# Sums of two blocks in one visit to TensorE's column tiles, with the register loads moved and one branch for both blocks

## The chip, the cores and the metric

The kernel runs on one core of a Trainium2 chip. The metric is the device time of one execution in microseconds (us), the median of several runs. Three runs of the kernel before took 2050.99 to 2051.27 us, median 2051.13.

## What is computed

A graph layer with 2500 nodes and 82500 edges, 256 features each, all in float32:

```python
h = relu(layernorm(x))
e = relu(edge_attr @ We1 + be1) @ We2 + be2          # 82500 x 256 -> 512 -> 256
msg = relu(h[src] + e)
out_h = segment_sum(msg, dst, num_segments=2500)      # dst is sorted
out = x + relu(((1 + eps) * h + out_h) @ Wn1 + bn1) @ Wn2 + bn2
```

The list of edges is sorted by its destination `dst`, so the edges of a small block hit few, neighbouring nodes.

## The kernel before

**Tiling.** The edges are cut into 162 blocks of 512 (`BLOCKS`, the last holds fewer). A block goes through these stages, each on the engine named, with semaphores between them:

- TR (VectorE, L699): transposes the block's features into `eT`; E_HI (ScalarE, L558) and E_LO (VectorE, L707) split it into a rounded part and a rest, since the products are made of three reduced-precision matmuls.
- M1 (TensorE, L430 to L432): the first edge layer, 24 matmuls of 512 columns into three PSUM banks `psH`. It waits for E_LO of its own block (`elo_done`).
- HIDDEN (ScalarE, L567 and L571) and HID_LO (VectorE, L724): bias, ReLU and the split of the hidden values, in four chunks. `hid` has two buffers, so ScalarE's third chunk waits for VectorE's first.
- M2 (TensorE, L445 to L447): the second edge layer, 48 matmuls of 256 columns into `psM`.
- MSG (VectorE, L732, then MSG_REST, L743, two instructions) and MSG_HI (ScalarE, L578): adds the gathered node rows `hg` and splits the messages into three bf16 pieces. Between the two instructions of MSG_REST stands a wait (L742).
- SEL (VectorE, L774): a 0/1 matrix that says which of 32 nodes (a window) each edge belongs to.
- AGG (TensorE, L458): the sum over the edges. 16 small matmuls with 32 columns of weights, placed side by side on the four column tiles of the array, into the bank `psA`.
- ADD (VectorE, L778 and twice L787): sums the three pieces into `summed` and adds it to two neighbouring windows of the accumulator `acc`.
- AGGX and ADDX: the same for further windows, if a block needs them. Both engines read how many there are (`more`) from the table `win_row` into a register; for that `value_load` is used, on TensorE at L464, on VectorE in `windows` at L760 and L761, which loads two values.

**Order.** The order on each engine is written out by hand, in a loop over pairs of blocks (79 passes on TensorE). TensorE's half pass for block b is M1(b), AGG(b - 2), M2(b - 1), AGGX(b - 2), where AGG begins with the register load. VectorE's `iteration(b)` (L901 to L910) is TR(b + 1), windows(b - 2), HID_LO(b), ADD(b - 2), E_LO(b + 1), SEL(b - 1), MSG(b - 1), ADDX(b - 2), with u = 0 for even b and u = 1 for odd b; its loop branch (L927) stands ahead of u = 0. ScalarE's is HIDDEN(b), E_HI(b + 1), MSG_HI(b - 1). SyncE loads the edge features when TR has freed their buffer, GpSimd gathers the node rows with indirect DMAs when MSG has freed `hg`.

Each engine has a sequencer that handles register instructions, branches and some waits in program order, and hands the other instructions to the engine.

Of the kernel before, what the change touches and what calls it, by code (L numbers as in the profile page):

```python
# [38 lines left out]
ALU = mybir.AluOpType  # L39
ACT = mybir.ActivationFunctionType  # L40
AX = mybir.AxisListType
# [5 lines left out]
P = 128  # L47
# [5 lines left out]
J = EB // P  # L53
Q = 32
# [3 lines left out]
BLOCKS = -(-EDGES // EB)  # L58
# [5 lines left out]
NW = WIN * P // Q  # L64
FQ = F // (P // Q)
PIECES = 3
# [9 lines left out]
def gnn_program(nc, x, src, dst, edge, We1, be1, We2, be2, Wn1, bn1, Wn2, bn2, eps, out):  # L76
    assert SKIP * SL == JL * P - LEFT and WIN % J == 0 and BLOCKS % 2 == 0 and JL <= 2 and BLOCKS > P and EB == 4 * P
    ctx = ExitStack()
    with ctx:
        def sb(name, shape, dt=F32):  # L80
            return ctx.enter_context(nc.sbuf_tensor(name, shape, dt))

        def bank(name, shape):
            return ctx.enter_context(nc.psum_tensor(name, shape, F32))
# [40 lines left out]
        part_id = sb("part_id", [P, 1])  # L125
        part_i = sb("part_i", [P, 1], I32)
        part_q = sb("part_q", [P, 1])
        summed = sb("summed", [P, FQ])
        ident = sb("ident", [P, P])
        dst_i = sb("dst_i", [P, 2, EB], I32)  # L130
        dst_f = sb("dst_f", [P, 2, EB])
# [10 lines left out]
        win_row = sb("win_row", [P, 4 * BLOCKS], I32)  # L142
# [19 lines left out]
        psT = [bank(f"psT{k}", [P, EB]) for k in range(KF)]  # L162
        psH = [bank(f"psH{i}", [P, EB]) for i in range(3)]
        psM = [bank(f"psM{q}", [P, 2, F]) for q in range(2)]
        psA = bank("psA", [P, PIECES, FQ])
        H_BANK = [0, 1, 2, 0]
        src_banks = [psM[q][:, :, :].rearrange("p a b -> p (a b)") for q in range(2)]
        dst_banks = [psT[k][:, :] for k in range(KF)]
# [53 lines left out]
        added = sem("added")  # L222
# [182 lines left out]
        def _(pe):  # L405
# [27 lines left out]
                                                start=False, stop=(k == KF - 1))  # L433
                    last.then_inc(m1_done, 1)

            def M2(b, par, kind, first=False, sets=J):
                hi, lo = w2[kind]
                pe.wait_ge(hlo_done, 4 * b + 4)
                for j in range(sets):
                    if j % 2 == 0 and not first:  # L440
                        pe.wait_ge(pre_done, 2 * b - 1 + j // 2)
                    ps = psM[j // 2][:, j % 2, :]
                    c = slice(j * P, (j + 1) * P)
                    for k in range(KH):
                        nc.tensor.matmul(ps, hid_hi[par][:, k, c], hi[:, k, :], start=(k == 0), stop=False)  # L445
                        nc.tensor.matmul(ps, hid_hi[par][:, k, c], lo[:, k, :], start=False, stop=False)  # L446
                        last = nc.tensor.matmul(ps, hid_lo[par][:, k, c], hi[:, k, :],  # L447
                                                start=False, stop=(k == KH - 1))
                    last.then_inc(m2_done, 1 if j + 1 < sets else 1 + J - sets)

            extra = pe.alloc_register("pe_further_windows")
            pe.reg_mov(extra, 0)

            def sum_window(par, s, sets):

                for j in range(sets):
                    for t in range(P // Q):
                        last = nc.tensor.matmul(psA[t * Q:(t + 1) * Q, :, :], s[:, j, :],  # L458
                                                msg_top[par][:, j, :, t * FQ:(t + 1) * FQ],
                                                start=(j == 0), stop=(j == sets - 1), tile_position=(0, t * Q))  # L460
                return last

            def AGG(b, par, first=False, sets=J):
                more = pe.value_load(win_row[0:1, bass.ds(4 * b + 1, 1)], min_val=0, max_val=NW - 1)  # L464
                before = pe.snap(extra, min_val=0, max_val=BLOCKS * NW)
                pe.wait_ge(mlo_done, 2 * b + 2)
                pe.wait_ge(sel_done, b + 1)

                if not first:
                    pe.wait_ge(added, b)  # L470
                    pe.wait_ge(addedx, before + 1)
                sum_window(par, sel[par], sets).then_inc(agg_done, 1)
                return before, more

            def AGGX(b, par, state, sets=J):

                before, more = state
                with pe.If(more > 0):
                    with pe.Fori(1, more + 1) as w:
                        pe.wait_ge(added, b + 1)  # L480
                        pe.wait_ge(selx_done, before + w)
                        pe.wait_ge(addedx, before + w)
                        sum_window(par, sel_x, sets).then_inc(aggx_done, 1)
                pe.reg_add(extra, extra, more)
# [10 lines left out]
            M1(2, 0, "e")  # L495
            M2(1, 1, "e")
            pe.wait_ge(wrow_in, 16)
            state = AGG(0, 0, first=True)
            AGGX(0, 0, state)

            with pe.Fori(0, LOOP) as i:
                for u in range(2):
                    b = 2 * i + 3 + u
                    M1(b, 1 - u, "e")
                    state = AGG(b - 2, 1 - u)
                    M2(b - 1, u, "e")
                    AGGX(b - 2, 1 - u, state)
            b = BLOCKS - 1
            M1(b, 1, "e", sets=JL)
            state = AGG(b - 2, 1)  # L510
            M2(b - 1, 0, "e")
            AGGX(b - 2, 1, state)
            M2(b, 1, "e", sets=JL)
            for par, sets in ((0, J), (1, JL)):
                state = AGG(b - 1 + par, par, sets=sets)
                AGGX(b - 1 + par, par, state, sets)

            pe.wait_ge(wlo_done, 3)
            for g in range(GROUPS + 1):
# [146 lines left out]
        def _(dve):  # L666
# [88 lines left out]
            def window(w):  # L755

                return acc[:, bass.ds(w, 1), :].rearrange("p o f -> p (o f)")

            def windows(b):
                w_first = dve.value_load(win_row[0:1, bass.ds(4 * b, 1)], min_val=0, max_val=NW - 1)  # L760
                more = dve.value_load(win_row[0:1, bass.ds(4 * b + 1, 1)], min_val=0, max_val=NW - 1)  # L761
                return w_first, more

            further = dve.alloc_register("dve_further_window")

            def window_at(w_first, k, last=NW - 1):

# [5 lines left out]
                    dve.wait_ge(agg_done, b - 1)  # L773
                nc.vector.tensor_tensor(sel[par][:, :, :], ids, wanted(b), ALU.is_equal).then_inc(sel_done, 1)  # L774

            def sum_pieces():

                return nc.vector.tensor_reduce(summed[:, :], psA[:, :, :].rearrange("p c f -> p f c"), AX.X, ALU.add)  # L778

            def ADD(b, w):  # L780
                w_first, _ = w
                w_next = window_at(w_first, 1, NW)
                dve.wait_ge(agg_done, b + 1)
                sum_pieces().then_inc(sum_done, 1)
                dve.wait_ge(sum_done, b + 1)
                for w, mask in ((w_first, in_first), (w_next, in_next)):
                    last = nc.vector.scalar_tensor_tensor(window(w), summed[:, :], mask[:, bass.ds(b, 1)], window(w),  # L787
                                                          ALU.mult, ALU.add)
                last.then_inc(added, 1)

            def ADDX(b, w):

                w_first, more = w
                with dve.If(more > 0):
                    before = dve.snap(extra, min_val=0, max_val=BLOCKS * NW)

                    def select(k):

                        nc.vector.scalar_tensor_tensor(sel_x[:, :, :], ids, first_id[:, bass.ds(k, 1)], wanted(b),
                                                       ALU.add, ALU.is_equal).then_inc(selx_done, 1)  # L800

                    select(1)
                    with dve.Fori(1, more + 1) as k:
                        dve.wait_ge(aggx_done, before + k)
                        sum_pieces().then_inc(sumx_done, 1)
                        dve.wait_ge(sumx_done, before + k)
                        w = window_at(w_first, k)
                        nc.vector.tensor_tensor(window(w), summed[:, :], window(w), ALU.add).then_inc(addedx, 1)
                        with dve.If(more > k):

                            select(k + 1)
                dve.reg_add(extra, extra, more)
# [88 lines left out]
            def iteration(b, half, u):  # L901

                TR(b + 1, half + u, 1 - u)
                w = windows(b - 2)
                HID_LO(b, u)
                ADD(b - 2, w)
                E_LO(b + 1, 1 - u)
                SEL(b - 1, 1 - u)
                MSG(b - 1, half - 1 + u, 1 - u)
                ADDX(b - 2, w)  # L910

            TR(3, 1, 1)
            HID_LO(2, 0, chunks=(0, 1))
# [4 lines left out]
            w = windows(0)  # L918
            E_LO(3, 1)
            dve.wait_ge(acc_zero, 1)  # L920
            ADD(0, w)
            SEL(1, 1, first=True)
            MSG(1, 0, 1)
            ADDX(0, w)
            iteration(3, 1, 1)

            with dve.Fori(0, LOOP - 1) as i:  # L927
# [4 lines left out]

            w = windows(b - 2)
            HID_LO(b, 1, sets=JL)
            ADD(b - 2, w)
            SEL(b - 1, 0)
            SEL(b, 1)
            next_w = windows(b - 1)
# [4 lines left out]
                nc.vector.tensor_tensor(acc[:, c, :], acc[:, c, :], h_own[:, c, :], ALU.add).then_inc(own_added, 1)  # L943
            MSG(b - 1, b // 2, 0)
            dve.wait_ge(own_added, GROUPS)
            ADDX(b - 2, w)
            dve.wait_ge(mhi_done, 2 * b)

            dve.wait_ge(m2_done, J * b + J)
# [2 lines left out]
                                    ).then_inc(pre_done, 2)  # L952
            dve.wait_ge(mhi_done, 2 * b + 2)
            MSG_REST(b, 1, JL)
            ADD(b - 1, next_w)
            ADDX(b - 1, next_w)
            w_lo(2, e_in[0], KF, *w1["n"])
            w = windows(b)
            ADD(b, w)
            ADDX(b, w)  # L960
            n_all = dve.snap(extra, min_val=0, max_val=BLOCKS * NW)
            dve.wait_ge(added, BLOCKS)
            dve.wait_ge(addedx, n_all + 1)
# [48 lines left out]
```

## Time and profile before

| | |
|---|---|
| median of 3 runs | 2051.13 us |
| the profiled execution, own time | 2054.36 us |
| its span | 2052.5 us |
| TensorE busy | 2001.4 us (98%) |
| VectorE busy | 1636.1 us (80%) |
| ScalarE busy | 1220.3 us (59%) |
| GpSimd busy | 849.3 us (41%) |
| granted TensorE clock, mean | 0.991 |

Busy time counts the work of an engine, not its register, branch and wait instructions. PE is TensorE's matmuls and PEld its weight loads, which run beside them; DVE is VectorE, ACT ScalarE, POOL GpSimd, SP SyncE. L430 is line 430 of the kernel. A name with a q behind it (DVEq, PEldq) is the engine's sequencer. A matmul's end is modelled, so rows of neighbouring matmuls overlap; their starts say more than their durations.

### The profile page before, as it was taken

The page shows a single profiled execution, that of the slowest core. Times are in us where ns is not written, and L with a number is a line of the kernel's source. Part 1 is how long each engine was busy: PE and PEld are TensorE (multiplying, and loading weights), DVE is VectorE, ACT ScalarE, POOL GpSimd, SP SyncE. Part 2 cuts the span into 40 slices and gives each one's busy share as a digit, 9 for nine tenths or more (in the row PEclk, how much of TensorE's full clock was granted, in tenths as well). Part 3 has the DMA queues.
Part 4 walks back from the last instruction along what each step waited for, and adds up shares of the span by engine and source line. Part 5 has one row for each costly group of instructions (what it writes and reads, how often), then busy time and mean ns, then how long its engine had stood idle before and what let it go on. Part 6 is the DMA issues. An engine that isn't in the chain of part 4 may idle for free.

```text
span 2052.5 us, 45934 instructions
## 1 busy us (share of the span) xinstructions
PE 2001.4 (98%) x14584; PEld 1742.2 (85%) x14585; DVE 1636.1 (80%) x2412; ACT 1220.3 (59%) x1847; POOL 849.3 (41%) x828
## 2 busy tenths in 40 slices
PE   4899999999999999999999999999999999999969
PEld 4788888888888888888888888888888888888858
DVE  8887888888788788878878878888887887888775
ACT  4665665665666566566566656656656665665643
POOL 4544443444444444344344444434444444443410
PEclk9999999999999999999999999999999999999989
DMA  7455554444444444434444444444444444444222
GB/s 172 114 107 100 97 103 88 82 91 93 82 87 94 85 84 92 89 82 88 96 82 87 94 85 84 91 90 82 88 96 82 86 93 87 84 91 91 64 62 80
DMA packets 396737, 186.03 MB, mean 91 GB/s; under 512 B 363684, under 2 KB 375024, under 8 KB 396722
## 3 DMA queue, kind: packets, MB, share of 16 engines
q1 hardware_dynamic: 362962, 99.03, 26.6%
q0 software_dynamic: 31104, 84.98, 17.3%
q10 hardware_dynamic: 2656, 1.84, 0.4%
q8 instruction: 8, 0.13, 0.0%
q14 instruction: 7, 0.06, 0.0%
HBM read 177.95 MB, written 5.19 MB: 89 GB/s over the span
## 4 chain that ended last, share of the span: by engine, by line
PE 95%; DVE 2%; DMA 1%; SPq 1%; issue 1%; ACT 0%; POOL 0%; ACTq 0%; DVEq 0%; POOLq 0%
PE psM L445 17%; PE psM L446 15%; PE psM L447 15%; PE psH L430 15%; PE psH L432 15%; PE psH L431 15%; PE psA L458 4%; DVE xh L862 1%; DMA xh<-in_x_dram 0%; SPq L275 0%; DMA h_rows<-h_sb 0%; DVE acc L943 0%; DMA hg<-h_rows,idx_now 0%; SPq L268 0%; POOL hg L368 0%
## 5 line engine op out<-in xcount | busy, mean ns | idle before, releaser
L368 POOL DMA_INDIRECT hg<-h_rows,idx_now x648 | 796.9, 1230 | 281.5 <-issue 153.9
L445 PE MATMUL psM<-w2e_hi,hid_hi 128*128 128x256 f32 x2580 | 741.3, 287 | 2.6 <-DVE pre L732 2.6
L447 PE MATMUL psM<-w2e_hi,hid_lo 128*128 128x256 f32 x2580 | 724.5, 281 | 0.0
L446 PE MATMUL psM<-w2e_lo,hid_hi 128*128 128x256 f32 x2580 | 724.4, 281 | 0.0
L430 PE MATMUL psH<-eT_hi,w1e_hi 128*128 128x512 f32 x1296 | 516.2, 398 | 17.0 <-DVE eT_lo L707 13.9
L571 ACT ACTIVATE hid<-psH,b1e 128x512 f32<-128x512 f32 x648 | 442.7, 683 | 149.2 <-DVE hid_lo L724 149.2
L578 ACT ACTIVATE msg<-pre 128x512 f32<-128x512 f32 x322 | 203.4, 632 | 548.9 <-DVE pre L732 548.9
L724 DVE TENSOR_TENSOR hid_lo<-hid,hid_hi 128x512 fp32r<-128x512 f32 x664 | 439.5, 682 | 106.5 <-ACT hid L571 105.9
L431 PE MATMUL psH<-eT_lo,w1e_hi 128*128 128x512 f32 x1296 | 514.3, 397 | 0.0
L432 PE MATMUL psH<-eT_hi,w1e_lo 128*128 128x512 f32 x1296 | 513.8, 396 | 0.0
L445 PEld LDWEIGHTS psM<-w2e_hi,hid_hi 128*128 128x128 f32 x2580 | 487.0, 189 | 29.6 <-issue 29.5
L743 DVE TENSOR_TENSOR msg<-msg 128x1024 f32<-128x1024 f32 x324 | 395.4, 1220 | 141.1 <-ACT msg L578 123.6
L446 PEld LDWEIGHTS psM<-w2e_lo,hid_hi 128*128 128x128 f32 x2580 | 487.4, 189 | 0.0
L447 PEld LDWEIGHTS psM<-w2e_hi,hid_lo 128*128 128x128 f32 x2580 | 486.5, 189 | 0.0
L567 ACT ACTIVATE hid_hi<-psH,b1e 128x512 fp32r<-128x512 f32 x648 | 444.2, 685 | 58.1 <-PE psH L432 5.6
L362 POOL COPY idx_now<-src_col 128x4 int32 (+1 forms) x162 | 30.1, 186 | 812.5 <-DVE pre L732 802.7
L732 DVE TENSOR_TENSOR pre<-psM,hg 128x512 f32<-128x512 f32 x322 | 220.7, 686 | 108.5 <-PE psM L447 106.7
L430 PEld LDWEIGHTS psH<-eT_hi,w1e_hi 128*128 128x128 f32 x1296 | 245.3, 189 | 70.9 <-DVE eT_lo L707 13.8
L432 PEld LDWEIGHTS psH<-eT_hi,w1e_lo 128*128 128x128 f32 x1296 | 245.4, 189 | 60.1
L431 PEld LDWEIGHTS psH<-eT_lo,w1e_hi 128*128 128x128 f32 x1296 | 245.7, 190 | 52.0
L707 DVE TENSOR_TENSOR eT_lo<-eT,eT_hi 128x1024 fp32r<-128x1024 f32 x167 | 203.3, 1217 | 5.8 <-ACT eT_hi L558 5.8
L699 DVE STREAM_TRANSPOSE eT<-e_in 128x1024 f32<-128x1024 f32 x162 | 200.5, 1238 | 0.8 <-DMA e_in<-in_edge_attr_dram 0.8
(97 smaller groups left out, 838.2 us busy)
## 6 DMA issues: line engine op xcount, KB each, us to landing
e_in<-in_edge_attr_dram SPq DMA_DIRECT2D x644, 128.0 KB, 4.1
hg<-h_rows,idx_now POOLq DMA_INDIRECT x648
h_rows<-h_sb SPq DMA_DIRECT2D x5, 512.0 KB, 2.9
h_sb<-xh SPq DMA_DIRECT2D x16, 160.0 KB, 4.8
out_dram<-pre SPq DMA_DIRECT2D x9, 256.0 KB, 2.1
xh<-in_x_dram SPq DMA_DIRECT2D x4, 512.0 KB, 7.4
hg<-in_x_dram SPq DMA_DIRECT2D x4, 512.0 KB, 4.2
hg<-in_L_gnn_We_dram ACTq DMA_DIRECT2D x4, 128.0 KB, 2.7
```

The source lines that it names most:

```text
L368: pool.indirect_dma_start(out=hg[par][:, j, :], out_offset=None, in_=htab, in_offset=bass.IndirectOffsetOnAxis(ap=idx_now[par][:, j:j + 1] ...
L430: nc.tensor.matmul(ps, hi[:, k, c], eT_hi[par][:, k, 0:n], start=(k == 0), stop=False)
L431: nc.tensor.matmul(ps, hi[:, k, c], eT_lo[par][:, k, 0:n], start=False, stop=False)
L432: last = nc.tensor.matmul(ps, lo[:, k, c], eT_hi[par][:, k, 0:n], start=False, stop=(k == KF - 1))
L445: nc.tensor.matmul(ps, hid_hi[par][:, k, c], hi[:, k, :], start=(k == 0), stop=False)
L446: nc.tensor.matmul(ps, hid_hi[par][:, k, c], lo[:, k, :], start=False, stop=False)
L447: last = nc.tensor.matmul(ps, hid_lo[par][:, k, c], hi[:, k, :], start=False, stop=(k == KH - 1))
L567: nc.scalar.activation(hid_hi[par][:, m, 0:n], psH[H_BANK[m]][:, 0:n], ACT.Relu, bias=b1[kind][:, m:m + 1])
L571: nc.scalar.activation(hid[:, m % 2, 0:n], psH[H_BANK[m]][:, 0:n], ACT.Relu, bias=b1[kind][:, m:m + 1]).then_inc(hfull_done, 1)
L724: nc.vector.tensor_tensor(hid_lo[par][:, m, 0:n], hid[:, m % 2, 0:n], hid_hi[par][:, m, 0:n].bitcast(F32), ALU.subtract).then_inc(hlo_done, 1)
L732: nc.vector.tensor_tensor(pre[q][:, :, :], psM[q][:, :, :], hg[par][:, 2 * q:2 * q + 2, :], ALU.add).then_inc(pre_done, 1)
L743: nc.vector.tensor_tensor(m[:, 0:sets, c + 1, :], m[:, 0:sets, c, :], top[:, 0:sets, c, :], ALU.subtract).then_inc(done, 2)
```

## The change

The sums of two blocks (AGG) are made one behind the other, once per pair of blocks, after the pair's second M1. For that `psA` has two banks (one is a bank of `psT`, used before only at the start) and `summed` two buffers. On TensorE the register loads of both blocks (`further`) and the running count (`so_far`) stand ahead of the pair's second M1, and one branch for both blocks' AGGX, taken if either has further windows, stands inside M2 behind its first quarter. On VectorE only the iterations with u = 0 have ADD and ADDX, now for two blocks: four register loads behind TR, both ADDs behind HID_LO, then one branch for both ADDX, and then E_LO. The second and later ADDs wait for the one before (`added`). At the end of the program the same calls get the new arguments, with the register load moved ahead of the last M1.

```diff
--- before.py
+++ after.py
@@ -125,7 +125,7 @@
         part_id = sb("part_id", [P, 1])
         part_i = sb("part_i", [P, 1], I32)
         part_q = sb("part_q", [P, 1])
-        summed = sb("summed", [P, FQ])
+        summed = [sb(f"summed{i}", [P, FQ]) for i in range(2)]
         ident = sb("ident", [P, P])
         dst_i = sb("dst_i", [P, 2, EB], I32)
         dst_f = sb("dst_f", [P, 2, EB])
@@ -162,7 +162,7 @@
         psT = [bank(f"psT{k}", [P, EB]) for k in range(KF)]
         psH = [bank(f"psH{i}", [P, EB]) for i in range(3)]
         psM = [bank(f"psM{q}", [P, 2, F]) for q in range(2)]
-        psA = bank("psA", [P, PIECES, FQ])
+        psA = [psT[1][:, 0:PIECES * FQ].rearrange("p (c f) -> p c f", c=PIECES), bank("psA", [P, PIECES, FQ])]
         H_BANK = [0, 1, 2, 0]
         src_banks = [psM[q][:, :, :].rearrange("p a b -> p (a b)") for q in range(2)]
         dst_banks = [psT[k][:, :] for k in range(KF)]
@@ -433,7 +433,7 @@
                                                 start=False, stop=(k == KF - 1))
                     last.then_inc(m1_done, 1)
 
-            def M2(b, par, kind, first=False, sets=J):
+            def M2(b, par, kind, first=False, sets=J, after_one=None):
                 hi, lo = w2[kind]
                 pe.wait_ge(hlo_done, 4 * b + 4)
                 for j in range(sets):
@@ -447,6 +447,8 @@
                         last = nc.tensor.matmul(ps, hid_lo[par][:, k, c], hi[:, k, :],
                                                 start=False, stop=(k == KH - 1))
                     last.then_inc(m2_done, 1 if j + 1 < sets else 1 + J - sets)
+                    if j == 0 and after_one is not None:
+                        after_one()
 
             extra = pe.alloc_register("pe_further_windows")
             pe.reg_mov(extra, 0)
@@ -455,26 +457,32 @@
 
                 for j in range(sets):
                     for t in range(P // Q):
-                        last = nc.tensor.matmul(psA[t * Q:(t + 1) * Q, :, :], s[:, j, :],
+                        last = nc.tensor.matmul(psA[par][t * Q:(t + 1) * Q, :, :], s[:, j, :],
                                                 msg_top[par][:, j, :, t * FQ:(t + 1) * FQ],
                                                 start=(j == 0), stop=(j == sets - 1), tile_position=(0, t * Q))
                 return last
 
-            def AGG(b, par, first=False, sets=J):
-                more = pe.value_load(win_row[0:1, bass.ds(4 * b + 1, 1)], min_val=0, max_val=NW - 1)
-                before = pe.snap(extra, min_val=0, max_val=BLOCKS * NW)
+            def further(b):
+
+                return pe.value_load(win_row[0:1, bass.ds(4 * b + 1, 1)], min_val=0, max_val=NW - 1)
+
+            def so_far():
+
+                return pe.snap(extra, min_val=0, max_val=BLOCKS * NW)
+
+            def AGG(b, par, before=None, sets=J):
                 pe.wait_ge(mlo_done, 2 * b + 2)
                 pe.wait_ge(sel_done, b + 1)
 
-                if not first:
-                    pe.wait_ge(added, b)
+                if before is not None:
+
+                    pe.wait_ge(added, b - 1)
                     pe.wait_ge(addedx, before + 1)
                 sum_window(par, sel[par], sets).then_inc(agg_done, 1)
-                return before, more
-
-            def AGGX(b, par, state, sets=J):
-
-                before, more = state
+
+            def AGGX(b, par, more, sets=J):
+
+                before = so_far()
                 with pe.If(more > 0):
                     with pe.Fori(1, more + 1) as w:
                         pe.wait_ge(added, b + 1)
@@ -495,25 +503,40 @@
             M1(2, 0, "e")
             M2(1, 1, "e")
             pe.wait_ge(wrow_in, 16)
-            state = AGG(0, 0, first=True)
-            AGGX(0, 0, state)
-
+            more = further(0)
+            AGG(0, 0)
+            AGGX(0, 0, more)
+
+            any_more = pe.alloc_register("pe_any_further_window")
             with pe.Fori(0, LOOP) as i:
-                for u in range(2):
-                    b = 2 * i + 3 + u
-                    M1(b, 1 - u, "e")
-                    state = AGG(b - 2, 1 - u)
-                    M2(b - 1, u, "e")
-                    AGGX(b - 2, 1 - u, state)
+                b = 2 * i + 3
+                M1(b, 1, "e")
+                M2(b - 1, 0, "e")
+                more_1, more_0, before = further(b - 2), further(b - 1), so_far()
+                pe.reg_add(any_more, more_1, more_0)
+                pair_more = pe.snap(any_more, min_val=0, max_val=2 * NW)
+                M1(b + 1, 0, "e")
+                AGG(b - 2, 1, before)
+                AGG(b - 1, 0, before)
+
+                def rest():
+
+                    with pe.If(pair_more > 0):
+                        AGGX(b - 2, 1, more_1)
+                        AGGX(b - 1, 0, more_0)
+
+                M2(b, 1, "e", after_one=rest)
             b = BLOCKS - 1
+            more, before = further(b - 2), so_far()
             M1(b, 1, "e", sets=JL)
-            state = AGG(b - 2, 1)
+            AGG(b - 2, 1, before)
             M2(b - 1, 0, "e")
-            AGGX(b - 2, 1, state)
+            AGGX(b - 2, 1, more)
             M2(b, 1, "e", sets=JL)
             for par, sets in ((0, J), (1, JL)):
-                state = AGG(b - 1 + par, par, sets=sets)
-                AGGX(b - 1 + par, par, state, sets)
+                more, before = further(b - 1 + par), so_far()
+                AGG(b - 1 + par, par, before, sets)
+                AGGX(b - 1 + par, par, more, sets)
 
             pe.wait_ge(wlo_done, 3)
             for g in range(GROUPS + 1):
@@ -762,6 +785,7 @@
                 return w_first, more
 
             further = dve.alloc_register("dve_further_window")
+            any_more = dve.alloc_register("dve_any_further_window")
 
             def window_at(w_first, k, last=NW - 1):
 
@@ -773,22 +797,25 @@
                     dve.wait_ge(agg_done, b - 1)
                 nc.vector.tensor_tensor(sel[par][:, :, :], ids, wanted(b), ALU.is_equal).then_inc(sel_done, 1)
 
-            def sum_pieces():
-
-                return nc.vector.tensor_reduce(summed[:, :], psA[:, :, :].rearrange("p c f -> p f c"), AX.X, ALU.add)
-
-            def ADD(b, w):
+            def sum_pieces(par):
+
+                return nc.vector.tensor_reduce(summed[par][:, :], psA[par][:, :, :].rearrange("p c f -> p f c"),
+                                               AX.X, ALU.add)
+
+            def ADD(b, par, w, first=False):
                 w_first, _ = w
                 w_next = window_at(w_first, 1, NW)
                 dve.wait_ge(agg_done, b + 1)
-                sum_pieces().then_inc(sum_done, 1)
+                sum_pieces(par).then_inc(sum_done, 1)
                 dve.wait_ge(sum_done, b + 1)
+                if not first:
+                    dve.wait_ge(added, b)
                 for w, mask in ((w_first, in_first), (w_next, in_next)):
-                    last = nc.vector.scalar_tensor_tensor(window(w), summed[:, :], mask[:, bass.ds(b, 1)], window(w),
+                    last = nc.vector.scalar_tensor_tensor(window(w), summed[par][:, :], mask[:, bass.ds(b, 1)], window(w),
                                                           ALU.mult, ALU.add)
                 last.then_inc(added, 1)
 
-            def ADDX(b, w):
+            def ADDX(b, par, w):
 
                 w_first, more = w
                 with dve.If(more > 0):
@@ -802,10 +829,10 @@
                     select(1)
                     with dve.Fori(1, more + 1) as k:
                         dve.wait_ge(aggx_done, before + k)
-                        sum_pieces().then_inc(sumx_done, 1)
+                        sum_pieces(par).then_inc(sumx_done, 1)
                         dve.wait_ge(sumx_done, before + k)
                         w = window_at(w_first, k)
-                        nc.vector.tensor_tensor(window(w), summed[:, :], window(w), ALU.add).then_inc(addedx, 1)
+                        nc.vector.tensor_tensor(window(w), summed[par][:, :], window(w), ALU.add).then_inc(addedx, 1)
                         with dve.If(more > k):
 
                             select(k + 1)
@@ -901,13 +928,20 @@
             def iteration(b, half, u):
 
                 TR(b + 1, half + u, 1 - u)
-                w = windows(b - 2)
+                if u == 0:
+                    w_1 = windows(b - 3)
+                    w_0 = windows(b - 2)
                 HID_LO(b, u)
-                ADD(b - 2, w)
+                if u == 0:
+                    ADD(b - 3, 1, w_1)
+                    ADD(b - 2, 0, w_0)
+                    dve.reg_add(any_more, w_1[1], w_0[1])
+                    with dve.If(dve.snap(any_more, min_val=0, max_val=2 * NW) > 0):
+                        ADDX(b - 3, 1, w_1)
+                        ADDX(b - 2, 0, w_0)
                 E_LO(b + 1, 1 - u)
                 SEL(b - 1, 1 - u)
                 MSG(b - 1, half - 1 + u, 1 - u)
-                ADDX(b - 2, w)
 
             TR(3, 1, 1)
             HID_LO(2, 0, chunks=(0, 1))
@@ -918,10 +952,10 @@
...
-            ADD(0, w)
+            ADD(0, 0, w, first=True)
...
```

## Rows read from the trace of the kernel before

**Rows 1.** The page, part 1: busy us (share of span) x instructions

```profile
PE 2001.4 (98%) x14584; PEld 1742.2 (85%) x14585; DVE 1636.1 (80%) x2412; ACT 1220.3 (59%) x1847; POOL 849.3 (41%) x828
```

**Rows 2.** Waits of TensorE: us in total, times, longest

```profile
PE psH L430 <- DVE eT_lo L707: 19.9, 4, 8.0
...
PE psA L458 <- DVE msg L743: 2.2, 1, 2.2
PE psH L430 <- issue: 0.4, 1, 0.4
```

**Rows 3.** Stretches: us, busy (x) of PE, PEld, DVE, ACT, POOL, PEclk, DMA, GB/s

```profile
1000.00:1023.94 23.94, 23.94 (x178) 20.86 (x178) 19.30 (x29) 14.64 (x23) 10.22 (x10) 1.00 0.41 86
```

**Rows 4.** Timeline, one half pass on TensorE: start, us, engine, what

```profile
1020.46 0.40 PE L432 MATMUL psH<-eT_hi,w1e_lo 128*128 128x512 f32 x1
1020.79 0.53 PE L458 MATMUL psA<-msg,sel 128*32 128x192 bf16 x16
...
1021.47 0.28 PE L446 MATMUL psM<-w2e_lo,hid_hi 128*128 128x256 f32 x1
...
1027.05 0.40 PE L430 MATMUL psH<-eT_hi,w1e_hi 128*128 128x512 f32 x1
...
1020.78 0.29 PEld L458 LDWEIGHTS psA<-msg,sel 128*32 128x32 bf16 x16 [0.36 <-issue]
```

**Rows 5.** Groups by line and form, TensorE: xcount, busy us, mean ns, idle before

```profile
L458 PE MATMUL psA<-msg,sel 128*32 128x192 bf16 x2580 | 85.6, 251 | 4.6 <-DVE acc L787 2.4 <-DVE msg L743 2.2
```

**Rows 6.** Timeline of VectorE in the same half

```profile
1019.21 1.24 DVE L699 STREAM_TRANSPOSE eT<-e_in 128x1024 f32<-128x1024 f32 x1
1020.45 1.29 DVE L724 TENSOR_TENSOR hid_lo<-hid,hid_hi 128x512 fp32r<-128x512 f32 x2
...
1023.66 0.35 DVE L778 TENSOR_REDUCE summed<-psA 128x64 f32<-128x192 f32 x1
...
1024.58 1.22 DVE L707 TENSOR_TENSOR eT_lo<-eT,eT_hi 128x1024 fp32r<-128x1024 f32 x1
```

**Rows 7.** Timeline of ScalarE in the same half

```profile
1021.18 0.69 ACT L571 ACTIVATE hid<-psH,b1e 128x512 f32<-128x512 f32 x1 [1.00 <-DVE hid_lo L724]
```

**Rows 8.** Lines of TensorE's sequencer, 1024 to 1031: ns min/median/max, first, last start

```profile
L478 PEldq COMPARE_BRANCH  x1: 208/208/208, 1024.9 to 1024.9; - x1
...
L464 PEldq FUSED_REGOPS  x2: 75/113/151, 1030.0 to 1030.5; - x2
...
L465 PEldq FUSED_REGOPS  x1: 56/56/56, 1030.8 to 1030.8; - x1
```

**Rows 9.** Lines of VectorE's sequencer, 1016 to 1021, in order of time

```profile
L742 DVEq EVENT_SEMAPHORE  x1: 21/21/21, 1018.0 to 1018.0; - x1
...
L794 DVEq COMPARE_BRANCH  x1: 56/56/56, 1018.1 to 1018.1; - x1
...
L927 DVEq COMPARE_BRANCH  x1: 56/56/56, 1018.4 to 1018.4; - x1
...
L760 DVEq FUSED_REGOPS  x2: 82/136/190, 1018.8 to 1019.2; - x2
...
L720 DVEq FUSED_REGOPS  x1: 65/65/65, 1020.3 to 1020.3; - x1
```

**Rows 10.** Timelines of VectorE and TensorE where M1 waits for E_LO

```profile
53.58 1.22 DVE L707 TENSOR_TENSOR eT_lo<-eT,eT_hi 128x1024 fp32r<-128x1024 f32 x1 [0.24 <-ACT eT_hi L558]
...
54.86 0.79 PE L430 MATMUL psH<-eT_hi,w1e_hi 128*128 128x512 f32 x1 [5.12 <-DVE eT_lo L707]
```

**Rows 11.** Timeline of TensorE at two waits, and the stretches around them

```profile
65.04 0.36 PE L445 MATMUL psM<-w2e_hi,hid_hi 128*128 128x256 f32 x1 [1.47 <-DVE pre L732]
...
1963.01 0.48 PE L430 MATMUL psH<-eT_hi,w1e_hi 128*128 128x128 f32 x1 [2.61 <-ACT hid L571]
...
60.00:70.00 10.00, 8.53 (x55) 7.44 (x55) 5.95 (x9) 8.06 (x11) 7.20 (x9) 0.95 0.63 132
1950.00:1970.00 20.00, 17.39 (x138) 15.96 (x138) 14.88 (x27) 9.59 (x19) 8.43 (x9) 0.83 0.40 106
```

## What is predicted, before the kernel ran

> **What bounds the kernel now.** I read the engine shares first, then TensorE's waits, then one half of the loop in the timelines of TensorE, VectorE and ScalarE, and last the lines of the register instructions. TensorE is busy 98% of the span and VectorE 80% [rows 1]. TensorE's waits add up to some 47 us in 12 places, the start and the end of the program; between them is nothing [rows 2], and two blocks take 23.94 us in which TensorE is busy all the time [rows 3]. So a change gains only what it takes off TensorE's own stream, and it loses whatever it makes TensorE wait.
>
> What TensorE's stream loses today is the visit to the column tiles. Around one visit [rows 4] the last matmul of the first layer starts at 1020.46 and the second of M2 at 1021.47, 1.01 us apart. Without the visit it would be one matmul of 512 columns (0.235) and one of 256 (0.12), so a visit costs 0.65 us. The 16 small matmuls together take 0.53 and one of them 0.25 [rows 4, 5], so they start within 0.28 us, four at a time: three steps of 0.093. Their own stream is 4 x 0.093 = 0.37, and the other 0.28 is the price of getting in and out.
>
> The other thing to see is how late VectorE is. In the half whose DVE iteration has u = 0 (loop branch at 1018.4), E_LO ends at 1024.58 + 1.22 = 1025.80 and TensorE starts M1 of that block at 1027.05 [rows 4, 6]. The slack is 1.25 us. VectorE's iteration up to E_LO is a chain, not spare time: TR ends at 1020.45 and HID_LO's first chunk starts at 1020.45; ScalarE's third `hid` waits 1.00 us for that chunk and starts at 1021.18 [rows 7]; HID_LO's third and fourth chunks wait for ScalarE; ADD follows at 1023.66 and E_LO 0.92 us later [rows 6].
>
> **The change part by part.**
>
> *Two visits become one.* Per pair of blocks TensorE drops one entry and exit. The second 16 matmuls cost at least 0.28 (their spread) and at most a whole visit, 0.65. I take 0.37 for four steps plus 0.03 for the wait instructions between the two sums, 0.40. That saves 0.65 - 0.40 = 0.25 us a pair, and the loop has 79 pairs: 20 us. The drain on entry is the idle 0.36 us of the weight loads [rows 4]. The Trainium skill, "TensorEngine Tiling (Array Packing)", Tiling Modes, says that a change of tiling mode drains TensorE while a change of tile does not; by it the second sum would cost its matmuls alone, and the saving would be 0.28 a pair, 22 us.
>
> *TensorE's register loads.* Both further() loads now stand between M2(b-1) and M1(b+1). One costs TensorE's sequencer 1030.0 to 1030.8, 0.8 us [rows 8]. Two, and some four short register instructions of at most 0.1 us, come to 1.9 to 2.0 us. At the end of M2 the sequencer is far ahead: the branch after M2 is handled at 1024.9 and M1 starts at 1027.05 [rows 4, 8], 2.1 us of cover. I take no cost; if the cover falls short it is up to 0.1 us a pair, 8 us. The branches of AGGX and of the loop hide there today; the one branch inside M2 stands behind 12 matmuls (1.4 us) and hides too. `more` is never above 0 in this data: L458 ran 2580 times, 161 x 16 + 4 [rows 5], so no body is entered.
>
> *VectorE's register loads.* This is the part that decides. In the iteration with u = 0 there are now four value loads, two for each of `windows(b - 3)` and `windows(b - 2)`, between TR and HID_LO; in the one with u = 1 there are none. Two loads take the sequencer from 1018.8 (first instruction of L760) to 1020.3 (L720, HID_LO's first), 1.5 us; then HID_LO at 1020.45 [rows 6, 9]. They can't start earlier: the sequencer stands at the wait of L742 until the first half of MSG_REST is done (1018.0), then come the branches and TR's own waits. Today they fit just behind TR, which ends at 1020.45. The change removes ADDX's branch ahead of the loop's (1018.1 to 1018.4, 0.3 us) and adds 1.5 us. HID_LO's first chunk starts 1.5 - 0.3 = 1.2 us later, at 1021.65, with VectorE idle meanwhile. ScalarE's third `hid`, its fourth, and HID_LO's last chunk all hang on it, so ADD starts 1.2 us later as well. Bounds: 0.3 (if only the first two loads cost anything and the others ran under TR) to 1.5. I take 1.2, which is all rows. The Trainium skill, "DMA: Bandwidth & Descriptors", Latency and other measured facts, gives about 0.6 us as the floor of a register load from a tensor; here one is spaced 0.75. By 0.6 the four would end some 0.5 us earlier, and the sum below would be lower by 0.5 x 79 = 40 us.
>
> *Two ADDs and the branch before E_LO.* The second ADD is the first's 0.92 us (1023.66 to 24.58) plus a wait instruction on `added` in each, 0.07: 1.06 together. Bounds 0.9 to 1.2. Then a register add and the branch stand ahead of E_LO, where today the sequencer's two instructions hide behind the 0.28 us of the last L787. ADDX's branch takes 0.2 to 0.3 today (1018.1 to 1018.4) and hides behind an instruction of 1.22 us; behind one of 0.28 it does not. I take 0.3 exposed, bounds 0.1 to 0.5.
>
> *The sum.* E_LO starts at 1024.58 + 1.2 + 1.06 + 0.3 = 1027.14 and ends at 1028.36. When TensorE stands waiting for E_LO, it starts 0.06 us after its end (54.86 against 53.58 + 1.22) [rows 10], and a first matmul without its weights loaded ahead loses about 0.1 more: M1 starts effectively at 1028.52. TensorE alone would be there at 1027.05 + 0.40 = 1027.45. It waits 1.07 us a pair. In the other half nothing is late: with no ADD and no register loads, E_LO is ready about 0.9 us ahead of M1 even though TR starts later after the stall (MSG follows E_LO, and MSG_REST ends some 0.4 us later against M1). So a pair changes by 1.07 - 0.25 = +0.82 us. VectorE's iterations with u = 0 number 79: 65 us. The profiled execution took 2054.4 us with a span of 2052.5, 3.2 above the median of 2051.1; the sum on it is 2119, on the median 2116.
>
> *What costs nothing.* psA in two banks and `summed` in two buffers remove only reuse that nobody waits for. The older block's sum is made a block later, ahead of which its MSG_REST has been done for 12 us. SyncE's loads of e_in hang on TR and have a whole block of room. GpSimd's gathers start with `pre`, whose next use is two blocks away. The tail of the program has the same instructions as before, with a load moved.
>
> **The rivals.**
>
> *Faster: the register loads stay hidden.* If VectorE's sequencer gets the four loads done under MSG_REST and TR, HID_LO starts at 1020.45 as now, and E_LO ends at 1025.80 + 1.36 = 1027.16. M1 could start at 1027.32, before TensorE's 1027.45. Then the pair saves 0.25: 2051 - 20 = 2031. The point from which it decides: E_LO may come 1.49 us later (27.45 - 0.16 - 25.80) without a stall and 1.74 us later before the gain is gone; the ADD and the branch use 1.36, so the loads may cost 0.13 for the whole gain and 0.38 for break-even. For it: today's two loads are almost wholly hidden. Against it: they end 0.1 us ahead of HID_LO, and the L742 wait holds the sequencer. The Trainium skill, "Advanced Engine Details and Errata", Engine Queue Depths, gives VectorE a queue of 8; by it several instructions could be handed over while registers are loaded, and that is this rival. Here only TR is there to be handed over.
>
> *A smaller loss.* The loads overlap in part or the branch hides: E_LO 0.4 to 0.6 us earlier than in my sum, so +0.2 to +0.4 a pair, 2067 to 2085.
>
> *The clock falls.* TensorE's granted clock is 1.00 in the loop, and it has never had to wait there. A wait of 1.47 us at 65.04 lies in a stretch with a clock of 0.95; one of 2.61 at 1963.01 in one with 0.83, between 1.2 and 2.4 GHz [rows 11]. A wait of 1.07 is nearer the first. If one first layer of every pair (24 matmuls, 5.6 us) ran at 1.2 GHz, that would be 5.6 x 79 = 442 us more, 2560.
>
> *The edit does nothing measurable*: gain and stall cancel, E_LO 1.74 later; 2051.
>
> **How the numbers follow.** My forecast, a stall of some 1.1 us a pair, has 0.68; its own range is 2087 to 2143, from the bounds of the ADD and the branch (E_LO's delay 2.2 to 2.9). A smaller loss 0.13, the faster rival 0.13, no change 0.03, the clock 0.03. Faster 0.13, same (within 0.2%, 4 us, which is what a measurement here can tell) 0.03, slower 0.84. The range 2072 to 2143 leaves out the faster side and the clock. Predicted 2116.
>
> **What would show each step.** In the changed kernel's VectorE timeline, idle time of about 1.2 us ahead of HID_LO's first chunk in every second block, and the loads of L760 and L761 twice each in one stretch of it and not at all in the next. L430 waiting for E_LO (L707 of before) some 79 times, about 1.1 us each, some 85 us in total. One idle time of 0.36 of the weight loads per 32 matmuls of the column tiles, and three VectorE instructions more between HID_LO and E_LO in that half. TensorE's busy share falling to about 94%. I am wrong if TensorE has no such wait, or if M1 of the even block waits too (then its register loads are not covered), or if matmuls behind the wait show half the clock.

## The result, and the profile after

The changed kernel took 2132.5 us (median of 4 runs, 2131.1 to 2134.7), the kernel before beside it 2051.2. The ratio is 1.0395, 95% interval 1.0377 to 1.0413: slower by 81 us, 1.03 us for each of the 79 pairs of blocks. It had been forecast at 2116, slower.

The page of the changed kernel, part 1 and part of part 4 (shares of the chain that ended last), and as its last line the same shares of the kernel before:

```profile
PE 1997.6 (94%) x14584; PEld 1757.1 (82%) x14585; DVE 1644.0 (77%) x2412; ACT 1210.0 (57%) x1847; POOL 850.8 (40%) x828
...
PE 45%; DVE 22%; issue 13%; DVEq 12%; ACT 6%; DMA 1%; SPq 1%; ACTq 0%; POOL 0%; POOLq 0%
PE psH L430 8%; PE psM L447 8%; PE psM L445 8%; PE psM L446 7%; PE psH L431 7%; PE psH L432 7%; DVE msg L766 5%; DVE eT_lo L730 5%; DVEq L783 4%; DVEq L784 4%; DVE hid_lo L747 3%; ACT hid L594 3%; DVE pre L755 3%; ACT msg L601 2%; DVE summed L802 2%
...
PE 95%; DVE 2%; DMA 1%; SPq 1%; issue 1%; ACT 0%; POOL 0%; ACTq 0%; DVEq 0%; POOLq 0%
```

The work is the same to the instruction [rows 1]; TensorE's share fell from 98% to 94%. TensorE holds 45% of the chain where it held 95%, and DVEq, VectorE's sequencer, holds 12% of it: L783 and L784 are the two register loads of `windows` (L760 and L761 before).

Waits of the changed kernel: TensorE's first, then VectorE's (us in total, times, longest):

```profile
PE psH L430 <- DVE eT_lo L730: 103.6, 82, 7.2
...
DVE hid_lo L747 <- issue: 117.2, 79, 1.6
```

M1 waited 4 times for E_LO before [rows 2], and now 82 times: one wait in each of 78 passes of the loop, and four outside it, three at the start and one at the end. VectorE idles 79 times ahead of HID_LO on nothing but its own sequencer, 1.48 us each.

One such pass on VectorE, then on TensorE's matmuls, its weight loads around the sums, and VectorE's sequencer (lines with their first and last start; L765 is the wait that was L742, L743 was L720):

```profile
1009.35 1.24 DVE L722 STREAM_TRANSPOSE eT<-e_in 128x1024 f32<-128x1024 f32 x1
1012.07 1.29 DVE L747 TENSOR_TENSOR hid_lo<-hid,hid_hi 128x512 fp32r<-128x512 f32 x2 [1.49 <-issue]
...
1015.28 0.35 DVE L802 TENSOR_REDUCE summed<-psA 128x64 f32<-128x192 f32 x1
...
1016.20 0.35 DVE L802 TENSOR_REDUCE summed<-psT 128x64 f32<-128x192 f32 x1
...
1016.91 0.28 DVE L814 SCALAR_TENSOR_TENSOR acc<-summed,in_next,acc 128x64 f32 x1
1017.35 1.22 DVE L730 TENSOR_TENSOR eT_lo<-eT,eT_hi 128x1024 fp32r<-128x1024 f32 x1 [0.17 <-issue]
...
1005.21 0.40 PE L430 MATMUL psH<-eT_hi,w1e_hi 128*128 128x512 f32 x1
...
1010.60 0.40 PE L432 MATMUL psH<-eT_hi,w1e_lo 128*128 128x512 f32 x1
1010.92 0.53 PE L460 MATMUL psA<-msg,sel 128*32 128x192 bf16 x16
1011.27 0.52 PE L460 MATMUL psT<-msg,sel 128*32 128x192 bf16 x16
1011.72 0.39 PE L445 MATMUL psM<-w2e_hi,hid_hi 128*128 128x256 f32 x1
1011.95 0.28 PE L446 MATMUL psM<-w2e_lo,hid_hi 128*128 128x256 f32 x1
...
1017.34 0.28 PE L447 MATMUL psM<-w2e_hi,hid_lo 128*128 128x256 f32 x1
1018.71 0.49 PE L430 MATMUL psH<-eT_hi,w1e_hi 128*128 128x512 f32 x1 [1.09 <-DVE eT_lo L730]
1019.04 0.40 PE L431 MATMUL psH<-eT_lo,w1e_hi 128*128 128x512 f32 x1
...
1030.11 0.40 PE L430 MATMUL psH<-eT_hi,w1e_hi 128*128 128x512 f32 x1
...
1010.92 0.29 PEld L460 LDWEIGHTS psA<-msg,sel 128*32 128x32 bf16 x16 [0.36 <-issue]
1011.22 0.33 PEld L460 LDWEIGHTS psT<-msg,sel 128*32 128x32 bf16 x16
...
L765 DVEq EVENT_SEMAPHORE  x1: 21/21/21, 1008.1 to 1008.1; - x1
...
L783 DVEq FUSED_REGOPS  x4: 75/136/211, 1008.8 to 1010.9; - x4
...
L743 DVEq FUSED_REGOPS  x1: 57/57/57, 1011.9 to 1011.9; - x1
```

HID_LO stood right behind TR before [rows 6]. Now TR ends at 1010.59, HID_LO starts at 1012.07, and in between the sequencer is still loading registers (1008.8 to 1011.9). E_LO ends at 1018.57 and TensorE's M1 starts at 1018.71. The 1.09 us in its brackets count from the modelled end of the matmul before. By the starts, M2's last matmul (1017.34) and its 0.12 us were over at 1017.46, so the stall is 1.25 us. The brackets of the other kernels are 0.16 us short in the same way, and differences between them hold. The gain is there as well: the second sum starts 0.35 us behind the first, and there is one entry and one exit for both.

### The profile page after: what moved, and what is told of

It is laid out like the page before. It is cut to its first block, busy times and chain, and to the rows that moved or that the text cites. A ratio compares the mean times of both kernels' runs of the same rounds, so it can differ in the third digit from the quotient of the medians.

```text
span 2132.8 us, 45938 instructions
## 1 busy us (share of the span) xinstructions
PE 1997.6 (94%) x14584; PEld 1757.1 (82%) x14585; DVE 1644.0 (77%) x2412; ACT 1210.0 (57%) x1847; POOL 850.8 (40%) x828
## 4 chain that ended last, share of the span: by engine, by line
PE 45%; DVE 22%; issue 13%; DVEq 12%; ACT 6%; DMA 1%; SPq 1%; ACTq 0%; POOL 0%; POOLq 0%
PE psH L430 8%; PE psM L447 8%; PE psM L445 8%; PE psM L446 7%; PE psH L431 7%; PE psH L432 7%; DVE msg L766 5%; DVE eT_lo L730 5%; DVEq L783 4%; DVEq L784 4%; DVE hid_lo L747 3%; ACT hid L594 3%; DVE pre L755 3%; ACT msg L601 2%; DVE summed L802 2%
## 5 line engine op out<-in xcount | busy, mean ns | idle before, releaser
L445 PE MATMUL psM<-w2e_hi,hid_hi 128*128 128x256 f32 x2580 | 733.4, 284 | 3.7 <-DVE pre L755 3.7
L430 PE MATMUL psH<-eT_hi,w1e_hi 128*128 128x512 f32 x1296 | 522.1, 403 | 100.7 <-DVE eT_lo L730 96.5
L755 DVE TENSOR_TENSOR pre<-psM,hg 128x512 f32<-128x512 f32 x322 | 213.7, 685 | 24.6 <-PE psM L447 22.4
```

Of the source, the lines that this page charges most:

```text
L430: nc.tensor.matmul(ps, hi[:, k, c], eT_hi[par][:, k, 0:n], start=(k == 0), stop=False)
```

## The experiments

Each kernel ran in 4 runs beside runs of the kernel before, which took 2051.6 us (beside x1 to x4) and 2050.6 us (beside x5 to x8).

**x4: only VectorE's register loads, in the kernel before.**

```diff
                 w = windows(b - 2)
+                if u == 0:
+                    windows(b - 2)
                 HID_LO(b, u)
```

> The kernel before with two more register loads (results unused) between TR and HID_LO in the iterations with u = 0, and nothing else of the change. Theory: HID_LO and E_LO come 1.55 us later against a slack of 1.25; with 0.13 from E_LO's end to the weight load and 0.1 for a cold first matmul M1 starts 0.5 us later a pair: +43 us, 2094 us. Rival (register loads are harmless there, the loss comes with the double ADD): 2051 to 2055 us.

Measured: 2088.0 us, ratio 1.0172 (1.0155 to 1.0189), +36 us or 0.46 a pair, where 43 us had been expected. Its TensorE waits and one idle time of VectorE:

```profile
PE psH L430 <- DVE eT_lo L707: 35.5, 82, 6.0
...
1014.80 1.29 DVE L724 TENSOR_TENSOR hid_lo<-hid,hid_hi 128x512 fp32r<-128x512 f32 x2 [1.45 <-issue]
```

Two register loads and nothing else make the kernel before 1.7% slower. They leave VectorE idle for 1.45 us, of which the slack swallows the first 1.0. This is the price of the loads at a place where nothing covers them, with the old order of sums.

**x2: two loads more in the changed kernel**, a third `windows(b - 2)` ahead of HID_LO.

> The changed kernel with two more register loads (results unused) behind the four, ahead of HID_LO. Theory: each pair of loads shifts HID_LO, E_LO and M1 by 1.55 us, one for one, since nothing has slack any more: +1.55 x 79 = +122 us over the changed kernel, 2255 us; the idle time ahead of HID_LO rises from 1.49 to 3.0 us. Rival (the loads mostly run beside other work and the loss has another cause): under +40 us.

Measured: 2322.0 us, ratio 1.1322 (1.1303 to 1.1341), +190 us over the changed kernel, 2.40 a pair where 1.55 was expected. The waits, VectorE's idle time, the loop's granted clock (stretch, length, busy of PE, PEld, DVE, ACT, POOL, PEclk, DMA, GB/s), and two waits of M1 with what follows them:

```profile
PE psH L430 <- DVE eT_lo L730: 202.1, 83, 7.2
...
1018.79 1.30 DVE L747 TENSOR_TENSOR hid_lo<-hid,hid_hi 128x512 fp32r<-128x512 f32 x2 [2.74 <-issue]
...
500.00:1500.00 1000.00, 914.18 (x6416) 799.54 (x6415) 707.46 (x1029) 531.51 (x807) 379.86 (x365) 0.95 0.39 77
...
1025.45 0.50 PE L430 MATMUL psH<-eT_hi,w1e_hi 128*128 128x512 f32 x1 [2.36 <-DVE eT_lo L730]
...
1026.32 0.63 PE L430 MATMUL psH<-eT_hi,w1e_hi 128*128 128x512 f32 x1
1026.75 0.63 PE L431 MATMUL psH<-eT_lo,w1e_hi 128*128 128x512 f32 x1
...
1032.48 0.39 PE L432 MATMUL psH<-eT_hi,w1e_lo 128*128 128x512 f32 x1
...
125.70 0.49 PE L430 MATMUL psH<-eT_hi,w1e_hi 128*128 128x512 f32 x1 [2.42 <-DVE eT_lo L730]
...
131.17 0.39 PE L432 MATMUL psH<-eT_hi,w1e_lo 128*128 128x512 f32 x1
```

The idle time ahead of HID_LO rose by 1.25 us (2.74 against 1.49, where 3.0 had been expected) and the wait by 1.27 (2.36 against 1.09), so the two added loads cost less than the 1.55 expected. The rest, 1.13 us a pair, is the clock. About 1 us behind the wait of 2.36 us the matmuls start 0.43 apart instead of 0.235, so 1.2 GHz where the changed kernel has 2.4, and the mean granted clock of the loop is 0.95. The first layer then takes 7.03 us from its first start to its last (1025.45 to 1032.48). Not every wait does this: behind the one of 2.42 us it takes 5.47 (125.70 to 131.17). In this trace the clock fell behind 61 of the 79 waits, and 61 times 1.5 us is about the excess.

**x5: one load more**, to part the two.

> The changed kernel with one more register load (result unused) behind the four, ahead of HID_LO. It lies between the changed kernel (wait for E_LO 1.09 us, clock 1.00) and the one with six loads (wait 2.36 us, clock 0.95). Theory: one load is 0.6 to 0.75 us, the wait 1.7 to 1.85 us, one for one on the time: +47 to +59 us over the changed kernel's 2132, 2180 to 2191, with the clock still at 1.00; the excess of the six loads over one for one was the clock alone. Rival (a wait of 1.8 us is enough to lower the clock): 1.1 to 1.2 us a pair on top, about 2275 us. Rival (loads cost more the more there are, without the clock): 2195 to 2240.

Measured: 2186.3 us, ratio 1.0661 (1.0642 to 1.0681), +54 us over the changed kernel, 0.68 a pair, inside the expected 2180 to 2191. A wait of M1, and the clock of the loop:

```profile
1020.41 0.49 PE L430 MATMUL psH<-eT_hi,w1e_hi 128*128 128x512 f32 x1 [1.67 <-DVE eT_lo L730]
...
500.00:1500.00 1000.00, 933.76 (x6923) 822.35 (x6922) 754.84 (x1096) 563.37 (x862) 402.54 (x393) 1.00 0.40 83
```

With the clock at 1.00 the added load is paid about one for one: the wait grew by 0.58, the pair by 0.68. That fits the theory's slope, and with the rows of x2 it shows that the excess there was the clock.

**x3: only the branch moved.** VectorE's `reg_add` and `If` over both ADDX stand behind E_LO and SEL; the four loads stay.

```diff
-                    dve.reg_add(any_more, w_1[1], w_0[1])
-                    with dve.If(dve.snap(any_more, ...) > 0):
...
                 E_LO(b + 1, 1 - u)
                 SEL(b - 1, 1 - u)
+                if u == 0:
+                    dve.reg_add(any_more, w_1[1], w_0[1])
+                    with dve.If(dve.snap(any_more, ...) > 0):
...
```

> The changed kernel with all four loads ahead of HID_LO, but the branch over both ADDX behind E_LO and SEL. Theory: only the exposed register add and branch go, 0.23 us ahead of E_LO a pair: -18 us, 2114 us. Rival (the branch is the main cost, by a refill of the instruction stream): 2060 or less.

Measured: 2111.6 us, ratio 1.0293 (1.0276 to 1.0310), 21 us under the changed kernel, 0.26 a pair (18 us had been expected). M1's wait is 0.84 instead of 1.09, and E_LO follows the last L814 with no idle time:

```profile
1006.81 0.49 PE L430 MATMUL psH<-eT_hi,w1e_hi 128*128 128x512 f32 x1 [0.84 <-DVE eT_lo L730]
...
1005.26 0.28 DVE L814 SCALAR_TENSOR_TENSOR acc<-summed,in_next,acc 128x64 f32 x1
1005.46 1.22 DVE L730 TENSOR_TENSOR eT_lo<-eT,eT_hi 128x1024 fp32r<-128x1024 f32 x1
```

The branch was a quarter of the loss, as sized, and no refill of the instruction stream shows.

**x1: the loads split.** Ahead of HID_LO only the two values that ADD needs; the two counts and the branch behind E_LO. `first_of` and `more_of` are the two loads of `windows`, each by itself.

```diff
                 if u == 0:
-                    w_1 = windows(b - 3)
-                    w_0 = windows(b - 2)
+                    w_1 = (first_of(b - 3), None)
+                    w_0 = (first_of(b - 2), None)
                 HID_LO(b, u)
...
                 E_LO(b + 1, 1 - u)
                 SEL(b - 1, 1 - u)
+                if u == 0:
+                    w_1, w_0 = (w_1[0], more_of(b - 3)), (w_0[0], more_of(b - 2))
+                    dve.reg_add(any_more, w_1[1], w_0[1])
+                    with dve.If(dve.snap(any_more, ...) > 0):
...
```

> The changed kernel, but ahead of HID_LO VectorE loads only the two first windows (two register loads, as many as the kernel before has there); the two counts of further windows are loaded, and their branch taken, behind E_LO and SEL. Theory (VectorE's four register loads make E_LO late): HID_LO's first chunk starts 5.4 us after M1 again, E_LO ends 0.92 us later than in the kernel before, inside its slack of 1.25 plus the 0.34 of the second sum; TensorE does not wait, and a pair saves 0.31 us against the kernel before: 2051 - 0.31 x 79 = 2027 us, ratio 0.988. Rival 1 (the second ADD, not the loads, is what E_LO can't bear): TensorE still waits and the time is 2060 or more. Rival 2 (TensorE's own reordered stream, or a branch inside M2, costs it): 2100 or more with no long wait for E_LO.

Measured: 2029.6 us, ratio 0.9893 (0.9876 to 0.9909): 103 us faster than the changed kernel, and faster than the kernel before by 22, near the expected 2027. Its waits, and the same half pass on VectorE and TensorE:

```profile
PE psH L430 <- DVE eT_lo L730: 19.8, 4, 7.2
...
1007.40 1.24 DVE L722 STREAM_TRANSPOSE eT<-e_in 128x1024 f32<-128x1024 f32 x1
1008.70 1.29 DVE L747 TENSOR_TENSOR hid_lo<-hid,hid_hi 128x512 fp32r<-128x512 f32 x2
...
1013.72 1.22 DVE L730 TENSOR_TENSOR eT_lo<-eT,eT_hi 128x1024 fp32r<-128x1024 f32 x1
...
1015.26 0.40 PE L430 MATMUL psH<-eT_hi,w1e_hi 128*128 128x512 f32 x1
```

HID_LO starts 0.06 us behind TR again, E_LO ends at 1014.94 and M1 starts at 1015.26 without a wait, 0.32 us later: the second ADD fits, with little to spare. TensorE has the four waits outside the loop and no more. Both rivals fall: neither the second ADD nor TensorE's new order costs anything by itself. Behind the four loads, where the slack is used up, the ADD's 0.92 us is part of the stall.

The last three kernels start from x1, where TensorE is the bound, and ask what the parts on TensorE are worth.

**x8: its register loads at the sums** instead of ahead of M1 (`M1(b + 1)` moved in front of the line with `further`).

> x1_more_late with TensorE's two register loads between the pair's second M1 and the sums, where the kernel before has its one. Theory: the sequencer reaches that place 2.7 us ahead of the sums and needs 1.6 to 1.8 for two loads and the rest, so they hide there too: within 3 us of 2029.6. Rival (the move ahead of M1 was needed): the wait for MSG_REST, now looked at only after the loads, or the loads themselves delay the sums by 0.1 us a pair or more, 2037 us or more.

Measured: 2028.3 us, ratio 0.9887 (0.9870 to 0.9903), the same as x1. The loads were hidden where they were, and moving them did nothing.

**x6: its register loads doubled**, two more ahead of M1.

> x1_more_late (2029.6 us, TensorE never waits in the loop) with TensorE's two register loads ahead of the pair's second M1 doubled to four (two results unused). Theory (its sequencer is about 2.1 us ahead at the end of M2, of which two loads and their company use 1.9): two more are exposed nearly whole, 1.3 to 1.5 us a pair, an idle time of TensorE ahead of that M1, 2030 + 103 to 119 = 2133 to 2149 us. Rival (the cover is much longer than seen, by a deeper queue): 2030 to 2050 us.

Measured: 2118.8 us, ratio 1.0325 (1.0308 to 1.0342), +89 us over x1, 1.13 a pair, under the expected 1.3 to 1.5. TensorE's waits:

```profile
PE psH L430 <- issue: 71.9, 80, 1.4
```

So the place ahead of M1 covers two loads and not four. Of the 1.5 us that two more would take, some 0.4 stayed hidden, so there was a little more room than the 2.1 us of cover against 1.9 to 2.0 of work had left.

**x7: its branch ahead of M2** instead of behind the first quarter.

> x1_more_late with TensorE's one branch ahead of M2 instead of behind its first quarter. Theory: there the queue holds only the 32 instructions of the second sum, 0.37 us of work, and the branch with its register instruction takes 0.3 to 0.5 us: exposed in part, +0.1 to +0.4 us a pair, 2037 to 2061 us. Rival (the place of the branch does not matter): within 3 us of 2029.6.

Measured: 2035.4 us, ratio 0.9923 (0.9906 to 0.9939), 6 us over x1 or 0.07 a pair. That is under the expected 0.1 to 0.4 and over the 3 us of its rival, so neither had the size. Its second sum and what follows:

```profile
1011.96 0.52 PE L460 MATMUL psT<-msg,sel 128*32 128x192 bf16 x16
1012.51 0.38 PE L445 MATMUL psM<-w2e_hi,hid_hi 128*128 128x256 f32 x1
```

M2 follows the second sum's start by 0.55 us, in the changed kernel by 0.45. A branch right behind the short matmuls is exposed by 0.1 us of its time; the change was right to put it inside M2, for a small gain.

## Why the prediction was right, and where it was off

The forecast was a stall of M1 behind E_LO once a pair, from VectorE's register loads, the second ADD and the branch, at 2116 us; measured 2132.5, inside its range. By its steps:

- **Two visits become one.** Forecast -0.25 a pair. From the last matmul of the first layer to the second of M2 it is now 1.35 us (1010.60 to 1011.95) where it was 1.01 [rows 4], so a second sum costs 0.34, not 0.40, and the saving is 0.31. x1, where nothing else is left, gained 22 us, 0.28 a pair. "TensorEngine Tiling (Array Packing)", Tiling Modes, in the Trainium skill has a drain for a change of mode and none for a change of tile; the trace agrees, the weight loads idle 0.36 us once per 32 matmuls.
- **TensorE's register loads at no cost.** Right: x1 has no wait of TensorE in the loop, and the other place in x8 gives the same time. x6 shows that the cover is thin.
- **VectorE's register loads: the mis-sized term.** Forecast 1.2 us, measured 1.49 of idle time. The four loads took 3.1 us (1008.8 to 1011.9), not 3.0, and the removed ADDX branch gave back 0.1 of the 0.3 counted on (from the wait L765 at 1008.1 to the first load at 1008.8; before 1018.0 to 1018.8). The sum that the prediction works out with the 0.6 us of "DMA: Bandwidth & Descriptors" (the Trainium skill), Latency and other measured facts, would have missed by more: the four take 0.78 each, though a fifth, from an address that was already in use, added only 0.6.
- **Two ADDs, 1.06.** Measured 0.92 for the second (1015.28 to 1016.20) and nothing for the added waits: too high by 0.14.
- **The branch, 0.3.** Measured 0.24 (E_LO could have started 0.20 behind the last L814, at 1017.11, and started at 1017.35); x3 gives 0.26.
- **From E_LO's end to M1, 0.06 and 0.1 for a cold start.** Measured 0.14 and 0.1 (the second matmul follows the first by 0.33 instead of 0.235): too low by 0.08.
- **The other half without a wait, 0.9 us of slack.** Right: E_LO ended at 1004.38 there, 0.83 us ahead of the M1 at 1005.21, and no pass of the loop has a second wait.

Together, TensorE alone would have been at M1 at 1017.46 and it ran from 1018.71 with 0.1 lost on the first matmul: a stall of 1.35 us where 1.07 was forecast. That the brackets say 1.09 is no confirmation of the 1.07, as they leave out the 0.16 and the 0.1. The stall came out larger by 0.28: the loads 0.29 and the way to M1 0.08 more, the ADD 0.14 and the branch 0.06 less, and TensorE itself 0.12 earlier, half of it from the cheaper second sum. With the saving of 0.31 the pair changes by +1.04, against the forecast 0.82 and 1.03 measured. The same comes out over 70 pairs of the loop, the kernel before first:

```profile
191.31 0.40 PE L430 MATMUL psH<-eT_hi,w1e_hi 128*128 128x512 f32 x1
...
1862.71 0.40 PE L430 MATMUL psH<-eT_hi,w1e_hi 128*128 128x512 f32 x1
...
197.55 0.49 PE L430 MATMUL psH<-eT_hi,w1e_hi 128*128 128x512 f32 x1 [1.10 <-DVE eT_lo L730]
...
1939.99 0.49 PE L430 MATMUL psH<-eT_hi,w1e_hi 128*128 128x512 f32 x1 [1.12 <-DVE eT_lo L730]
```

A pair took 23.88 us before and 24.89 after, +1.01, or 80 of the 81 us. The one pair that the prediction measured, 23.94 us [rows 3], was slightly long. Two more points on its working: its range took the bounds of the ADD and the branch and left out those of the loads (0.3 to 1.5), though the loads were the largest miss and came out at the upper bound. And the waits it counts as 12 places are 13, which changes nothing.

Of the rivals, the one with the hidden loads rested on VectorE's queue ("Advanced Engine Details and Errata", Engine Queue Depths, in the Trainium skill). The trace shows that the depth did not help here: the sequencer comes to HID_LO's own register instruction (L743) at 1011.9, behind the last load, and VectorE is idle from 1010.59 until it gets there. The clock rival did not happen at a wait of 1.09 us. x2 shows that it was a real one, but at some 90 us and not the 442 that the prediction put on it.

## What to carry to other kernels

An engine with 20% of idle time can still hold the chain that the bottleneck hangs on: before work is gathered into one half of a loop, work out the slack of that half, and count the register loads and branches of the engine's sequencer in it, here 0.6 to 0.8 us a load. Put only those loads ahead of a chain that its next instruction needs, and the rest behind a long instruction that is already handed over: here that turned a loss of 4% into a gain of 1%. A cheap test of such a suspicion is to add one more register load at the place and see whether the time follows it one for one.

## What the runs showed of the hardware

- Waits of TensorE of 1.09 and 1.67 us (by the brackets) in every pair left the granted clock of the loop at 1.00. Waits of some 2.36 us in the same place brought it to 0.95: behind 61 of 79 of them the matmuls ran at 1.2 GHz (0.43 us apart) for some 3 us. On average that cost 1.13 us a pair, nearly as much as the 1.27 by which the wait itself had grown.
- A register load that nothing covers held VectorE up for 0.78 us each where four stood in a row, and for some 0.6 each where one or two more repeated an address (x5, x2). The load instruction itself is recorded with 0.30:

```profile
L783 DVEq TENSOR_LOAD <-win_row x2: 301/302/304, 1009.0 to 1010.5; - x2
```

- At the end of M2 TensorE's sequencer had room for two register loads and the register instructions with them, and not for four: two more cost 1.13 us of 1.5.
